# State-space product in its PSUM bank, end phase by rows, norms by log and exp, feed-forward in four steps

## What was changed

Four edits. (1) In the state-space stages the product of the second channel block is written over its own input, the PSUM bank with the spread row, and scanned from there; the first block's stays in SBUF. (2) All norms take `exp(-0.5 * ln(var + eps))` on ScalarE in place of a square root on ScalarE and a reciprocal on VectorE. (3) A feed-forward of the local layers takes four steps: each gate block has its own matmul and its own gelu, the gelus stand between the copies of the second step, and the products and the output stand in the fourth. (4) The end phase adds on GpSimd, turns each chunk with tokens on partitions, takes mean and variance with `bn_stats`/`bn_aggr`, scales by rows, and stores each chunk; the separate store is gone.

```diff
-    act.activation(std, var_bank, ACT.Sqrt, bias=eps).then_inc(ln.std, 1)
+    act.activation(log, var_bank, ACT.Ln, bias=eps).then_inc(ln.log, 1)
+    act.wait_ge(ln.log, n + 1)
+    act.activation(rstd, log, ACT.Exp, scale=-0.5).then_inc(ln.rstd, 1)
...
-    dve.wait_ge(ln.std, n + 1)
-    dve.reciprocal(rstd, std).then_inc(ln.rstd, 1)
...
-        bu = sb("b_times_u", [P, 2, DB, CH])
+        bu = sb("b_times_u", [P, 2, CH])
...
                 if prior:
-                    pe.wait_ge(bu_ready, at(b, half, 2 * STATES, 2 * (s - 1)))
+                    pe.wait_ge(h_ready, at(b, half, 2 * STATES, 2 * (s - 1)))
...
+                    term = (bu[:, s % 2, :], b_bank[s % 2][:, :])
+                    if prior:
+                        dve.wait_ge(h_ready, at(b, half, 2 * STATES, 2 * (s - 2) + 1))
                     for d in range(DB):
-                        if prior:
-                            dve.wait_ge(h_ready, at(b, half, 2 * STATES, 2 * (s - 2) + d + 1))
-                        dve.tensor_tensor(bu[:, s % 2, d, :], du[half][:, d, :], b_bank[s % 2][:, :], ALU.mult).then_inc(bu_ready, 1)
+                        dve.tensor_tensor(term[d], du[half][:, d, :], b_bank[s % 2][:, :], ALU.mult).then_inc(bu_ready, 1)
...
-                        dve.tensor_tensor_scan(h[:, s % 2, d, :], decay, bu[:, s % 2, d, :], start, ALU.mult,
+                        dve.tensor_tensor_scan(h[:, s % 2, d, :], decay, term[d], start, ALU.mult,
...
# local layers, ScalarE
+                if piece == 2:
+                    ff_gelu(F, g, 0)
                 keep_qk(t, i, 0)
                 keep_qk(t, i, 1)
                 if has_a:
                     square(t + 1, 1)
+                if piece == 2:
+                    ff_gelu(F, g, 1)
                 keep_qk(t, i, 2)
                 keep_qk(t, i, 3)
...
                     square(t + 1, 2)
+                if piece == 2:
+                    ff_gelu(F, g, 2)
+                    act.preload_act_table_set("natural_log_exp_and_others")
...
-                if piece == 1:
-                    ff_gelu(F, g)
                 if has_a:
                     inverse_norms(t + 1, 1)
                     values(t + 1, i_n % 2, 1, None)
+                if piece == 1:
+                    act.preload_act_table(ACT.Gelu)
...
# local layers, TensorE (VectorE's products and sum follow in the same way)
-                elif piece == 2:
+                elif piece == 2:
+                    ff_gate(F, g, 2)
+                elif piece == 3:
                     ff_linear(F, g, 0)
-                    ff_linear(F, g, 1)
+                    ff_linear(F, g, 2)
...
                 elif piece == 1:
-                    ff_gates(F, g, t * 2 + 2)
+                    ff_gate(F, g, 0)
+                    ff_gate(F, g, 1)
                 elif piece == 2:
-                    ff_linear(F, g, 2)
+                    ff_linear(F, g, 1)
...
-                if piece == 2:
+                if piece == 3:
                     ff_out(F, g)
...
# end phase
+                    pool.tensor_tensor(total[c % 4][0:LD, :], up, kept[c % 4][0:LD, :], ALU.add)
+                    pool.tensor_tensor(total[c % 4][LD:P, :], down, kept[c % 4][LD:P, :], ALU.add).then_inc(e_sum, 1)
...
+                    for j in range(per):
+                        ins = pe.transpose(banks[c][:, j * P:j * P + P], total[c % 4][:, j * P:j * P + P], ident)
...
+                    act.activation(log[:, at], moments[:, at, 1], ACT.Ln, bias=eps).then_inc(e_log, 1)
+                    act.wait_ge(e_log, c + 1)
+                    act.activation(rstd[:, at], log[:, at], ACT.Exp, scale=-0.5).then_inc(e_rstd, 1)
...
+                        ins = dve.tensor_scalar(raw[:, t, :], banks[c][:, j * P:j * P + P], moments[:, t, 0:1], rstd[:, t:t + 1],
+                                                ALU.subtract, ALU.mult)
...
+                        ins = dve.bn_stats(stats[:, c * per + j, :], banks[c][:, j * P:j * P + P])
...
+                        ins = dve.bn_aggr(moments[:, c * per + j, :], stats[:, c * per + j, :])
```

More of the change, by code:

```diff
@@ L137, in _ @@
                 act.activation(X[:, g * CH:g * CH + CH], bank[g % 2][:, :], ACT.Copy).then_inc(kept, 1)
[L140 to L173, removed]
 def norm_all(nc, sem, ln, X, out, vec, mean_w, eps, vectors, banks, mem):
@@ L179, in norm_all @@
     mean_bank, var_bank = banks
-    buf = [[mem.enter_context(nc.sbuf_tensor(f"norm_{k}{i}", [P, CH], F32)) for k in ("cent", "cent_sq", "std", "rstd")]
+    buf = [[mem.enter_context(nc.sbuf_tensor(f"norm_{k}{i}", [P, CH], F32)) for k in ("cent", "cent_sq", "log", "rstd")]
            for i in range(2)]
@@ L265, in mamba @@
         select = sb("select", [LOW, 2 * STATES, P], BF16)
-        ln2_buf = [sb(f"ln2_{k}", [P, CH]) for k in ("cent", "cent_sq", "std", "rstd")]
+        ln2_buf = [sb(f"ln2_{k}", [P, CH]) for k in ("cent", "cent_sq", "log", "rstd")]
         x_in = sb("x_in", [P, DB, TAPS - 1 + SEQ])
@@ L554, in post @@
                 if k == 8:
-                    norm_std(act, ln2, at(b, half, 1, 0), o_bank[:, :], ln2_buf[2][:, :], eps)
+                    norm_rstd(act, ln2, at(b, half, 1, 0), o_bank[:, :], ln2_buf[2][:, :], ln2_buf[3][:, :], eps)
             def body(b, half, has_post, has_pre):
@@ L1703, in column, with feed_forward_at @@
             return T % BATCH * PITCH + i * P
+        def feed_forward_at(T, i):
+            if i == 0:
+                return T - 1, 0, 3
+            return (T, 0, i - 5) if i >= 5 else (T - 1, 1, i - 1)
         def cols(t, at, n):
@@ L1859, in _ @@
                         next_layer_goes_on(L - 1)
-                    if L > 0 and i == 3:
+                    if L > 0 and i == 4:
                         next_feed_forward(L - 1)
@@ L1945, in turn_qk, with score @@
                 ins.then_inc(qk_turned, 1)
-            def score(T, i, gelus):
+            def score(T, i):
                 t = T * TILES + i
@@ L2019, in ff_var, with ff_gate @@
                 pe.matmul(f_b[1][:, :], lhsT=mean_w, rhs=f_s[:, :], start=True, stop=True).then_inc(f_var, 1)
-            def ff_gates(T, g, subs):
+            def ff_gate(T, g, m):
                 n = T * HALVES + g
-                if g == 0:
+                lo, size = FF_BLOCKS[m]
+                if g == 0 and m == 0:
                     pe.wait_ge(w1_loaded, T // BATCH * 16 + 16)
                 pe.wait_ge(f_xn, n + 1)
[L2027 to L2032, removed]
+                if m == 2:
+                    pe.wait_ge(f_gelu, n * 3 + 1)
+                pe.matmul(f_b[m % 2][0:size, :], lhsT=w_1[:, FFI + lo:FFI + lo + size], rhs=f_c[:, :], start=True, stop=True).then_inc(f_gate, 1)
             def ff_linear(T, g, m):
@@ L2120, in _ @@
             ff_var(T, 1)
-            ff_gates(T, 1, None)
             for m in range(3):
+                ff_gate(T, 1, m)
+            for m in (1, 0, 2):
                 ff_linear(T, 1, m)
@@ L2199, in ff_scale, with ff_gelu @@
                 act.activation(f_c[:, :], f_c[:, :], ACT.Identity, scale=vec[:, 0:1], bias=vec[:, 1:2]).then_inc(f_xn, 1)
-            def ff_gelu(T, g):
+            def ff_gelu(T, g, m):
                 n = T * HALVES + g
[L2204 to L2212, removed]
+                size = FF_BLOCKS[m][1]
+                if m == 0:
+                    if g == 0:
+                        act.wait_ge(b1_loaded, T // BATCH * 16 + 16)
+                    at_least(act, f_out, n)
+                act.wait_ge(f_gate, n * 3 + m + 1)
+                act.activation(gl[0:size, m, :], f_b[m % 2][0:size, :], ACT.Gelu, bias=b_1[0:size, 3 + m:4 + m]).then_inc(f_gelu, 1)
             def step(T, i, has_c, has_a, takes, feeds):
@@ L2281, in _ @@
             ff_scale(T, 1)
-            ff_gelu(T, 1)
+            act.preload_act_table(ACT.Gelu)
+            for m in range(3):
+                ff_gelu(T, 1, m)
         @block.vector
@@ L2392, in step @@
                 if piece == 2:
-                    ff_product(F, g, 2)
+                    ff_product(F, g, 1)
                 if has_c:
@@ L2411, in _ @@
                 step(T, i, True, i < TILES - 1, True)
+            ff_product(T, 0, 0)
+            ff_product(T, 0, 2)
+            ff_add(T, 0)
             add_x(T, TILES - 1)
@@ L2414, in _ @@
             ff_norm(T * HALVES + 1)
-            for m in range(3):
+            for m in (1, 0, 2):
                 ff_product(T, 1, m)
@@ L2419, in local_layers @@
         layers.close()
-        landed = [sem(f"d_x_landed{i}") for i in range(2)]
+        landed = [sem(f"d_x_landed{i}") for i in range(4)]
         e_sum = sem("d_end_sum_ready")
-        e_ln = Norm(sem, "d_end_ln")
-        e_done = sem("d_end_done")
-        fx = [rot[:, i, 0, :] for i in range(2)]
-        fc, fq, fl, fr = (rot[:, i, 1, :] for i in range(4))
+        e_turned = sem("d_end_turned")
+        e_stats = sem("d_end_stats_ready")
+        e_moments = sem("d_end_moments_ready")
+        e_log = sem("d_end_variance_log_ready")
```

(33 more changed lines are left out.)

105 lines of the change are left out of this document (57 added, 48 removed).

## The computation

```python
def _layernorm(x, w, b):
    mu = jnp.mean(x, axis=-1, keepdims=True)
    var = jnp.mean(jnp.square(x - mu), axis=-1, keepdims=True)
    return (x - mu) * jax.lax.rsqrt(var + LN_EPS) * w + b
...
def step(h, inp):                                # state-space, 16 states, 256 channels
    d_t, b_t, c_t, u_t = inp
    dA = jnp.exp(d_t[..., None] * A)
    h = dA * h + (d_t * u_t)[..., None] * b_t[:, None, :]
    y = jnp.einsum('bdn,bn->bd', h, c_t)
    return (h, y)
...
def ffn_layer(x, g, bln, W1, b1, W2, b2):        # in each of the 6 local layers
    mu = x.mean(-1, keepdims=True)
    var = ((x - mu) ** 2).mean(-1, keepdims=True)
    xn = (x - mu) / jnp.sqrt(var + 1e-05) * g + bln
    hg = xn @ W1 + b1
    a, gate = jnp.split(hg, 2, -1)
    return a * jax.nn.gelu(gate, approximate=False) @ W2 + b2
...
for i in range(DEPTH):
    x = attn_layer(shift_tokens(x), Wqkv[i], q_scale[i], k_scale[i], Wo[i]) + x
    x = ffn_layer(shift_tokens(x), ln_g[i], ln_b[i], W1[i], b1[i], W2[i], b2[i]) + x
```

## The kernel as it stood

| what | before |
|---|---|
| median of 3 runs | 7023.97 us (7015.75 to 7031.79) |
| the profiled execution | 7055.23 us, span 7053.5 us |
| busy over the span: PE, DVE, ACT, POOL | 85%, 64%, 56%, 47% |
| busy in 2500 to 3000 us (state-space "c"): PE, DVE, ACT, POOL | 347.15, 478.19, 267.01, 291.42 us |
| busy in 4000 to 5000 us (local layers): PE, DVE, ACT, POOL | 897.42, 666.31, 710.30, 617.74 us |
| busy in 6950 to 7053.5 us (end phase, store): PE, DVE, ACT, POOL | 36.78, 46.86, 16.27, 0.00 us |

### Profiler output for the unedited kernel

The page is one execution under the profiler, slowest core; times in us unless marked ns, Lnnn a source line. Parts: engine busy times, 40 slices in busy tenths (PEclk is TensorE's granted clock), DMA queues, the critical chain, the costliest instruction groups (busy, mean ns, idle before and its releaser), DMA issues. The chain is left out here.

```text
span 7053.5 us, 176516 instructions
## 1 busy us (share of the span) xinstructions
PE 6020.8 (85%) x68480; PEld 3049.9 (43%) x68480; DVE 4536.9 (64%) x6094; ACT 3952.5 (56%) x7209; POOL 3300.9 (47%) x2521
## 2 busy tenths in 40 slices
PE   6888799999998667748998998898899888988994
PEld 2333333323222222215555555555555555555552
DVE  5999322246534899986666666666666666666663
ACT  2333243325535555526776777677677676767772
POOL 3666100010001555646665666666666566656660
PEclk7998899859758777869999999999999999999996
DMA  0000000010000000012222222222222222222221
GB/s 21 1 0 0 24 0 0 4 41 13 10 7 4 0 1 0 0 67 61 57 56 77 56 56 68 66 56 56 74 59 57 66 67 57 57 73 59 57 60 32
DMA packets 180357, 269.04 MB, mean 38 GB/s; under 512 B 40768, under 2 KB 67087, under 8 KB 178575
## 3 DMA queue, kind: packets, MB, share of 16 engines
q1 hardware_dynamic: 179470, 257.11, 14.0%
HBM read 42.47 MB, written 12.78 MB: 8 GB/s over the span
## 5 line engine op out<-in xcount | busy, mean ns | idle before, releaser
L2300 DVE TENSOR_TENSOR d_rotated<-d_p_bank,d_rotary 128x1024 f32<-128x1024 f32 x768 | 940.5, 1225 | 969.5 <-ACT d_squares L2139 946.1
L1884 POOL TENSOR_TENSOR d_units<-d_rotated,d_inverse_norms 128x512 f32<-128x512 f32 x768 | 968.1, 1285 | 1229.4 <-ACT d_inverse_norms L2157 1227.6
L1932 PE MATMUL d_p_bank<-d_w_qkv,d_x 128*128 128x512 f32 x2304 | 1206.9, 615 | 186.7 <-ACT d_v L2147 112.8
L2139 ACT ACTIVATE d_squares<-d_p_bank 128x512 f32<-128x512 f32 x768 | 837.1, 1090 | 514.6 <-PE d_p_bank L1932 514.4
L1877 POOL TENSOR_TENSOR d_rotated<-d_rotated 128x512 f32<-128x512 f32 x768 | 966.8, 1275 | 227.5 <-DVE d_rotated L2300 223.9
L1487 DVE TENSOR_REDUCE q_piece_max<-q_s_bank 128x1 f32<-128x512 f32 (+3 forms) x608 | 396.4, 662 | 376.5 <-PE q_s_bank L1277 194.8
L598 POOL TENSOR_TENSOR c_state_times_c<-c_state,c_c_rows 128x512 f32<-128x512 f32 x256 | 464.5, 1834 | 347.7 <-DVE c_state L698 291.9
L1412 ACT ACTIVATE q_probs<-q_t_bank 128x512 f32<-128x512 f32 (+3 forms) x768 | 360.3, 491 | 438.8 <-PE q_t_bank L1305 298.3
L1932 PEld LDWEIGHTS d_p_bank<-d_w_qkv,d_x 128*128 128x128 f32 x2304 | 372.6, 191 | 408.6 <-issue 245.4
L598 POOL TENSOR_TENSOR a_state_times_c<-a_state,a_c_rows 128x512 f32<-128x512 f32 x256 | 438.0, 1731 | 231.5 <-DVE a_state L698 184.7
L456 PE MATMUL c_y_bank<-c_state_times_c,ident 128*128 128x512 f32 x512 | 353.7, 801 | 214.7 <-POOL c_state_times_c L598 167.0
(11 more groups left out here) (328 smaller groups left out, 11020.6 us busy)
## 6 DMA issues: line engine op xcount, KB each, us to landing
d_v_windows<-d_v SPq DMA_DIRECT2D x1152, 128.0 KB
d_v_windows<-d_v SPq DMA_DIRECT2D x768, 64.0 KB
d_w_qkv<-in_d_wqkv SPq DMA_DIRECT2D x36, 256.0 KB, 5.8
q_q_all<-q_parts_dram SPq DMA_DIRECT2D x128, 64.0 KB
rotary_of_layers<-d_rotated SPq DMA_DIRECT2D x5, 1024.0 KB, 3.9
d_rotary<-rotary_of_layers SPq DMA_DIRECT2D x10, 512.0 KB, 5.9
q_parts_dram<-q_q_parts SPq DMA_DIRECT2D x8, 384.0 KB, 4.5
d_w_o<-in_d_wo SPq DMA_DIRECT2D x6, 512.0 KB, 6.6
```

The lines of the kernel that those rows point to most:

```text
L1884: pool.tensor_tensor(unit_qk[:, n, :, :].rearrange("p h d -> p d h"), rot[:, n, 0, :].rearrange("p (d h) -> p d h", h=8), inv_n[:, 8 * n:8 ...
L1932: pe.matmul(p_b[n % 2][:, :], lhsT=xs[i % 2][:, :], rhs=w_qkv[:, n * LANES:n * LANES + LANES], start=True, stop=True).then_inc(proj, 1)
L2139: act.activation(sq[:, n % 2, :].rearrange("p (h d) -> p d h", h=8), p_b[n % 2][:, :].rearrange("p (d h) -> p d h", h=8), ACT.Square).then ...
L2300: dve.tensor_tensor(out, x, turn, ALU.mult).then_inc(rope_ready, 1)
```

## On the chip

The edit saved 3.7% of the run time.

The changed kernel took 6763.86 us in the median of 4 runs (6731.95 to 6777.14), the kernel before 7019.86 us in 4 runs beside it. The ratio is 0.9628, 95% interval [0.9589, 0.9666]: faster by 3.7%. The profiled execution of the changed kernel has a span of 6753.2 us, 300.3 us less than the one profiled before.

A forecast was written before the change was run, and what follows sets the result against it. VectorE was taken to pace the state-space stages, TensorE (about 90% busy) the local layers, a serial chain the end phase. Savings of 120 + 10 + 3 + 40 + 70 = 243 us gave 6780 us, range 6710 to 6865 us.

The forecast's parts named there:

- State-space stages, the bank: Second scan's input in PSUM: about 1.2 us for it and a quicker GpSimd, 0.3 us per state step, about 40 us per stage.
- when GpSimd waits: State-space scans with both inputs in SBUF: 1.22 us each while GpSimd waits, 1.4 to 1.5 us while it multiplies.
- State-space stages, the reciprocals: Eight reciprocals of 3.33 us leave VectorE in each stage, 27 us, not all converting; 60 us per stage counted in all.
- Opening norm and experts: Opening norm, a VectorE chain with a reciprocal per chunk: 10 us saved; expert stage, TensorE's: 3 us saved.
- Local layers: Spreading gelus and table loads removes about 2 us of TensorE waits per feed-forward; 0.9 us net for each of 48, about 40 us.
- gives over half of it back: Local layers: each gelu now precedes a bank copy TensorE awaits, returning over half of about 2 us saved per feed-forward.
- End phase: Eight serial chunks of 11.86 us become pipelined by rows, paced by two GpSimd sums at 2.6 to 3.5 us: 70 us saved.

## Afterwards

### Why the prediction was right, and where its terms were not

Forecast were 6780 us in a range of 6710 to 6865; measured were 6763.86 us. The sum was right within a quarter of a per cent, but that is partly luck. In stages of the profiled executions, 120 us forecast for the state-space stages were 133.7, 40 for the local layers 72.8, 70 for the end phase 77.6; against that, the 13 us of gain forecast for the opening norm and the experts were 22.3 us of loss. Together 243 us forecast were 261.8 us. The profiled executions lie another 38.5 us apart in the multi-query stage and the joints, which the forecast left out: 300.3 us, against 256 us between the medians.

**The main cause** of the 256 us is three edits, each read from a stage's length. The largest is the product put over its PSUM bank, which took 58.9 us off the first state-space stage and 52.2 us off the second, 111 us together: with it put back into SBUF alone they took 617.4 and 760.4 us instead of 558.5 and 708.2 us. The end phase by rows took 77.6 us off (150.4 to 72.8 us); no run puts it back alone, but its timeline shows 3.12 us a chunk in place of 11.86 us in series, 70 us over eight chunks. The four-step feed-forward took 72.8 us off the local layers (3736.2 to 3663.4 us), and put back to three steps alone they took 3757.1 us. The fourth edit, the norms by log and exp, brought next to nothing outside the end phase: with square root and reciprocal put back the ratio to the kernel before was 0.9605 [0.9582, 0.9628], against 0.9628 [0.9589, 0.9666] with log and exp.

**State-space stages, the bank (forecast about 40 us a stage).** That the two engines hold each other up was right; how, and how much, was not. The forecast took 0.3 us for each of 128 state steps, for a second scan that it expected to fall from 1.4 to 1.5 us to about 1.2 us, and for a quicker GpSimd. The second scan was never slow: it took 1.22 us before and after, and the 1.5 us were the mean of it and of a first scan of 1.68 us. Even the pair of scans that the forecast read as 1.22 us each "when GpSimd waits" (from 406.27 us) has a product of GpSimd start beside its second scan, at 407.62 us. The traces show a chain. A second scan with two SBUF inputs starts 0.16 us before GpSimd's product for the first block and holds it up (2.11 us on average instead of 1.27 us); GpSimd's product for the second block is then late, and is still under way when the next state's first scan starts, which has two SBUF inputs as well and is held up in turn. With both products in SBUF this happened at 99 of 128 first scans, which took 1.84 us, against 1.25 us for the other 29; with the second product in the bank at 61 of 128, which took 1.39 us. These counts are from the first stage. There the first scans' own time fell by 48 us, of the stage's 58.9 us, and that of the second scans not at all; VectorE's split of the B and C rows, which also has two SBUF inputs, took 12 us less. That is 0.46 us a state (58.9 / 128), and 0.41 us in the second stage.

It matters which scan goes to PSUM: with the first scan reading the bank and the second SBUF, the stages took 592.7 and 755.5 us, 34.2 and 47.3 us more, mostly because GpSimd's product stayed at 1.738 us; 11 to 12 us a stage were another wait, of the first scan for the product that had come to stand just ahead of it. By the Trainium skill, page "SBUF — State Buffer", section "Who interferes with whom", a VectorE instruction with two SBUF inputs contends with a GpSimd instruction that reads SBUF, one with at most one SBUF input does not, and whichever issues first blocks the other. The trace agrees on all three: the second scan, ahead of GpSimd, kept its 1.22 us whatever its inputs while GpSimd's product lost 0.84 us, and first scans with one input in PSUM took 1.25 us whether GpSimd was under way at their start or not.

**State-space stages, the reciprocals (forecast 27 us a stage, not all converting).** This term was too large: of a removed busy time about 20 of 27 us were counted as gain, on an engine that was 91% busy in the first stage and 96% in the second. With the reciprocals put back alone the stages grew by 12.1 and 2.3 us. In the second, VectorE was busy 20.2 us less with Ln and Exp and the stage was 2.3 us shorter; 13.5 us reappeared as VectorE's wait for ScalarE's split of the B and C rows, in six places of up to 2.3 us. A table load of ScalarE is behind that wait: with one load in place of two per norm it was 2.2 us, but the stage got only 2.7 us shorter. So 60 us a stage, forecast as 40 plus part of 27, were measured as 76.4 and 57.3 us with quite another division.

**Opening norm and experts (forecast 10 and 3 us shorter).** Both had the wrong sign. The opening ran 6.7 us longer and the experts 15.6 us (581.3 to 596.9 us; with square roots again 584.5). The forecast had named the cause, "ScalarE's extra table loads may take its place", and then counted it as a gain. Before, the opening norm needed one table for all chunks; Ln and Exp got a load of 1.28 us each in every chunk, and the chunk went from 5.29 to 6.65 us. With the set that holds both functions asked for ahead, the chunk took 3.14 us, the first scan came at 90.5 instead of 112.2 us and the experts took 586.3 us. In the experts TensorE's wait for a gelu was 13.9 us with Ln and Exp and 0.9 us with square roots. The Trainium skill, page "ScalarE: Activation LUTs", section "Table sets: the hidden batching unit", says that Ln and then Exp take one load, as one set has both. This case's traces disagree where nothing asks for that set: two loads per norm. They agree as soon as the kernel asks for it.

**Local layers (forecast 40 us, "gives over half of it back").** The right mechanism with too small a net. The block of gelus and table loads was indeed what held up ScalarE's copy of v: TensorE's wait for that copy fell by 107.7 us, and with the feed-forward back in three steps it was 112.8 us again. Of this, 80.5 us came back as the wait for the copy of the turned q, before which a gelu stands: the giving back was three quarters. What the forecast left out are smaller waits, for the turned k (15.1 us less), for the product before the output matmul (16.8 us, gone), for GpSimd's units (5.9) and for the output weights (9.0, gone), and on the other side 46.4 us more of waits for which the profile names no releaser, so that all waits fell by 26.2 us. The rest of the stage's 72.8 us is shorter busy time of TensorE, 44.6 us in a trace with all its records, of which an estimated 27 us go with a mean granted clock of 0.986 in place of 0.980. That the new order as a whole is worth 50 us or more is shown, by 3736.2 and 3757.1 us with three steps and 3658.4 to 3685.8 us with four; how it divides between waits and clock stays open.

**End phase (forecast 70 us).** Measured 77.6 us. The forecast let GpSimd's sums pace it at 2.6 to 3.5 us a chunk. It was 3.12 us, but paced by ScalarE with its two loads of 1.28 us; with the loads gone, a chunk took 2.47 us, about the 2.2 to 2.6 us of GpSimd's two sums. The number was right by luck, the reason was not.

**What the forecast could not see.** The multi-query stage, whose code is the same in all kernels, took 798.4 us in the trace before and 768.2 us after. Over eight traces it took 744.1 us at a mean granted clock of 0.79 of full speed, 753.6 at 0.78, 762.2 and 768.2 at 0.76, 798.4 at 0.72, and 820.4 to 820.6 at 0.70. These means lie between the two levels, 1.2 and 2.4 GHz; ahead of it stands the expert stage, in which TensorE is 95 to 97% busy at a mean of 0.94 to 0.95. Thirty of the 300 us between the two profiled spans are this, and not the change. Why the share of the lower level differs from run to run stays open.

### What to carry to other kernels

When VectorE and GpSimd work side by side, look for VectorE instructions with two SBUF inputs that stand beside a GpSimd one, and move one input of just that instruction to PSUM; the gain shows on both engines, and here the choice of the other scan kept only 25 and 5 of 59 and 52 us. Where one line of a kernel stands for two instructions in turn, take their times apart before pricing one of them: a mean of 1.5 us was here one scan of 1.68 and one of 1.22 us. Before an activation is swapped to free another engine, count the table loads it brings per call and name one set for the functions that follow each other. Compare stages between the same events, not whole runs: a stage that nobody touched moved by 76.5 us here, more than most of the edits.

### What was not expected of the hardware

- GpSimd's 128x512 product was 33% longer (1.736 against 1.305 us) by the place of one operand of another engine's instruction, and the engine that started first lost nothing (the second scan took 1.22 us with two SBUF inputs and with one in PSUM). The next scan, which started while GpSimd was under way, lost 0.59 us (1.84 against 1.25 us).
- VectorE writes its result over the PSUM bank that it reads in 0.685 us, against 0.672 us into SBUF, and the second scan reads it there in 1.22 us, as long as from SBUF.
- Ln followed by Exp was given two loads of 1.28 us, in each of the 32 norms and 8 end-phase chunks, although the same program uses a set with both elsewhere.
- The same instructions of the multi-query stage took 744.1 to 820.6 us, in step with the granted clock.
